# Attention and gather-scatter experts on eight cores: later x loads, 4 KB result runs, third block's operands on GpSimd, one normalisation per head

## What was changed

- The scheduler's model has a spill (`x_scratch<-xw`) land 25 us later than before for blocks 0 to 2 and 15 us later for the others. The real spill isn't changed; the place of the next load of x in SyncE's queue is. A unit of the output projection is open to the scheduler only once its x load has been placed.
- The ReLU writes `inr` in another order of groups: a tile of 128 rows holds, for each of four experts, every second group instead of 32 groups in a row, so that two groups' results of 1024 bf16 each are neighbours in DRAM. A pair of stores of 512 KB in 2 KB runs becomes one of 1 MB in 4 KB runs; the reads keep runs of 8 KB, with a stride of 128 KB between partitions instead of 64 KB.
- `spread_out` for the third block of a batch (`pmc` into `pr`) is done by GpSimd; the model's cost is 0.7 us instead of 0.5.
- A head's normalisation is one reciprocal of 4 columns and one multiplication of 512 columns over both banks, instead of two of each.

```diff
@@ -211,7 +211,7 @@
     x2T = [sb(f"x2T{i}", 512, BF16) for i in range(4)]
     lg = sb("lg", 512, F32)
     gm = sb("gm", 16, F32)
-    rc = [sb(f"rc{i}", 2, F32) for i in range(2)]
+    rc = [sb(f"rc{i}", 4, F32) for i in range(2)]
     bst = [sb(f"bst{i}", 12, F32) for i in range(6)]
     bag = [sb(f"bag{i}", 2, F32) for i in range(6)]
     rsd = [sb(f"rsd{i}", 4, F32) for i in range(6)]
@@ -535,14 +535,14 @@
         count["head"] += 1
         slot = k % 3
         assert k < 3 or ptn_free[slot] is not None
-        for hb in range(2):
-            ra = P.dve(lambda e, hb=hb: e.reciprocal(rc[hb], view(PV[hb], 128, (132, 2))), [rc_free[hb], t],
-                       cost=0.17)
-            rc_free[hb] = P.dve(lambda e, hb=hb: e.tensor_tensor(
-                view(pTn[slot], hb * 256, (128, 2), (1, 128)), view(PV[hb], 0, (132, 2), (1, 128)),
-                view(rc[hb], 0, (1, 2), (0, 128)), ALU.mult), [ptn_free[slot], ra], cost=0.45)
-            free[4 + hb] = rc_free[hb]
-        ptn_tok[(n, h)] = (slot, rc_free[1])
+        i = k % 2
+        ra = P.dve(lambda e: e.reciprocal(view(rc[i], 0, (2, 2), (1, 2)), view(X, 128, (512, 2), (132, 2))),
+                   [rc_free[i], t], cost=0.17)
+        rc_free[i] = P.dve(lambda e: e.tensor_tensor(
+            view(pTn[slot], 0, (256, 2), (128, 2), (1, 128)), view(X, 0, (512, 2), (132, 2), (1, 128)),
+            view(rc[i], 0, (2, 2), (1, 2), (0, 128)), ALU.mult), [ptn_free[slot], ra], cost=0.75)
+        free[4] = free[5] = rc_free[i]
+        ptn_tok[(n, h)] = (slot, rc_free[i])
         ptn_free[slot] = None
         chain["T"].append(Unit(0.0, lambda: n == 0 or (n - 1) in at_free, lambda: [ptn_tok[(n, h)][1]],
                                lambda: unit_t(n, h)))
@@ -621,6 +621,8 @@
             x2f_tok[(LAST, tl)] = t2
             return
         spill_tok[(s, tt)] = P.dma("gpsimd", dx2[s, tt * 128: tt * 128 + 128, :], buf, f"d_sp{t4}", [t2])
+
+        P.when[spill_tok[(s, tt)]] += 25.0 if n < 3 else 15.0
         xw_free[t4] = spill_tok[(s, tt)]
         when_reached([xw_free[t4]], lambda: load_x(n + 1, t4))
 
@@ -633,11 +635,11 @@
 
     pmc_free = {}
 
-    def spread_out(dst, src, off, after):
-
-        return P.dve(lambda e: e.tensor_tensor(
+    def spread_out(dst, src, off, after, put=None):
+
+        return (put or P.dve)(lambda e: e.tensor_tensor(
             view(dst, 0, (128, 4), (1, 128)), view(src, off, (0, 4), (1, 128)),
-            view(msk, 0, (1, 4), (0, 128)), ALU.mult), [const_tok["msk"]] + list(after), cost=0.5)
+            view(msk, 0, (1, 4), (0, 128)), ALU.mult), [const_tok["msk"]] + list(after), cost=0.7)
 
     def gate_half(n, part):
         bt = BATCH[n]
@@ -726,7 +728,7 @@
         operand = pmd + [pr[i // 2][:, i % 2 * 512: i % 2 * 512 + 512] for i in range(4)] + x2T
         ready = {k: pmt_tok[blocks[k]] for k in (0, 1, 3)}
         for i in range(4):
-            ready[2] = spread_out(operand[8 + i], pmc, i * 128, [pmt_tok[blocks[2]], pr_free[i // 2]])
+            ready[2] = spread_out(operand[8 + i], pmc, i * 128, [pmt_tok[blocks[2]], pr_free[i // 2]], P.pool)
         pmc_free[s] = ready[2]
 
         def gather(c, k, pair):
@@ -792,9 +794,11 @@
                     free[r] = v
                     relus = []
                     for b in range(4):
+
                         dst = bass.AP(inr.tensor, inr.offset + 32 * b * inr.ap[0][0] + r * 2048 + b * 32,
-                                      [[inr.ap[0][0], 32], [128, 16], [1, 32]])
-                        src = tmp[b * 32: b * 32 + 32, r * 512: r * 512 + 512].rearrange("p (a g) -> p a g", g=32)
+                                      [[inr.ap[0][0], 32], [256, 8], [128, 2], [1, 32]])
+                        src = bass.AP(tmp.tensor, tmp.offset + 32 * b * tmp.ap[0][0] + r * 512,
+                                      [[tmp.ap[0][0], 32], [64, 8], [1, 2], [2, 32]])
                         if b < 3:
                             relus.append(P.act(lambda e, dst=dst, src=src: e.activation(
                                 out=dst, in_=src, func=AF.Relu), [zero[r], v], cost=0.63))
@@ -868,12 +872,11 @@
                 inr_free[s] = t
 
             def store():
-                for half in range(2):
-                    rps_tok[(s, rr)] = P.dma(
-                        "sync", bass.AP(drp.tensor, drp.offset + (half * 4096 + rr * 256) * 1024,
-                                        [[1024, 128], [128 * 1024, 2], [1, 1024]]),
-                        view(rpn[k], half * 1024, (2048, 2), (1, 1024)),
-                        f"d_rps{k}", scat_done.get(s - 1, []) + evs)
+                rps_tok[(s, rr)] = P.dma(
+                    "sync", bass.AP(drp.tensor, drp.offset + 8 * rr * 65536,
+                                    [[2048, 128], [4 * 65536, 2], [1, 2048]]),
+                    rpn[k].rearrange("p (a d) -> p a d", a=2),
+                    f"d_rps{k}", scat_done.get(s - 1, []) + evs, size=1048576)
                 rpn_free[k] = rps_tok[(s, rr)]
                 if rr == 15:
                     for tt in range(4 if s < LAST else 10):
@@ -890,7 +893,7 @@
 
     def load_rpe(s, tt):
         i = rpe_place(s, tt)
-        src = bass.AP(drp.tensor, drp.offset + (tt // 8 * 4096 + tt % 8 * 4) * 1024, [[32768, 128], [1, 4096]])
+        src = bass.AP(drp.tensor, drp.offset + tt * 4096, [[65536, 128], [1, 4096]])
         rpe_tok[(s, tt)] = P.dma("sync", rpl[i], src, f"d_rpe{i}",
                                  all_stored(s) + [rpe_free[i]] + u_free[s], size=1048576)
 
@@ -973,7 +976,7 @@
         qb = n % NQB
         if 0 < n <= NB:
             chain["WO"] += spread(
-                [(lambda: (n - 1, 7) in at_tok and len(wo_tok) == 4, lambda t4=t4: [at_tok[(n - 1, 7)], xw_tok[(n - 1, t4)]],
+                [(lambda t4=t4: (n - 1, 7) in at_tok and len(wo_tok) == 4 and (n - 1, t4) in xw_tok, lambda t4=t4: [at_tok[(n - 1, 7)], xw_tok[(n - 1, t4)]],
                   lambda t4=t4, hf=hf: unit_wo(n - 1, t4, hf)) for t4 in range(4) for hf in range(2)],
                 n + 0.01, n + (0.35 if qb == 0 else 0.20))
             chain["GATE"] += spread([(lambda: (n - 1, 3) in x2b_tok, pre, go) for go, pre in gate_units(n - 1)],
```

## The program it belongs to

```python
q = (x @ Wq + bq).reshape(B, T, 8, 128) + pe          # 8 heads, one shared K and V
k, v = split(x @ Wkv + bkv); k = k + pe
attn = softmax(causal(q k^T / sqrt(128))) v            # per head
x = layernorm(x + concat(attn) @ Wo)
# experts: rows in groups g of 32; 128 experts (32 x 4 sets)
logits = x @ Wc + bc + tie                             # tie: 0 to 1e-6 over a group
perm = (logits == max over the 32 rows of a group)     # each expert picks one row per group
permuted = perm^T x                                    # gather
inner = relu(permuted W1 + b1)                         # 1024 -> 32, per expert
result = perm (inner W2 + b2)                          # 32 -> 1024, scattered back
x = layernorm(x + result)
```

## Where the time went without the edit

| what | value |
|---|---|
| median of 3 runs | 1826.83 us (1825.36 to 1935.43) |
| profiled execution | 1834.76 us |
| its span, slowest core (2) | 1833.2 us; the 8 cores 1795.7 to 1833.2 us |
| granted TensorE clock, mean of each core | 0.947 to 0.953 |
| PE busy | 1535.1 us (84%) |
| VectorE (DVE) busy | 1138.6 us (62%) |
| ScalarE (ACT) busy | 986.9 us (54%) |
| GpSimd (POOL) busy | 523.0 us (29%) |
| DMA | 383.18 MB in 120965 packets, mean 209 GB/s |

### Profiler output for the unedited kernel

How to read it: one execution, slowest core, us unless ns; L and a number is a source line. 1 busy time by engine, 2 the same in 40 slices (tenths; PEclk the granted TensorE clock), 3 DMA queues, 4 the chain that set the end, 5 groups by cost and what they waited for, 6 DMA issues and landing times.

```text
span 1833.2 us, 36120 instructions; the slowest of 8 cores (1795.7 to 1833.2 us)
## 1 busy us (share of the span) xinstructions
PE 1535.1 (84%) x15030; PEld 831.1 (45%) x15296; DVE 1138.6 (62%) x2302; ACT 986.9 (54%) x1416; POOL 523.0 (29%) x906
## 2 busy tenths in 40 slices
PE   4899999899979988888987989878997999776633
PEld 2465666535535555434544645433553646322100
DVE  1565444787555657886654565887655565776745
ACT  3554656376847536265764725357574847156500
POOL 1144040304012154701203062530302134730046
PEclk9999999999999999999999999999999999889855
DMA  8999992436566698943748597953647679868997
GB/s 206 222 137 150 152 199 36 158 119 168 176 195 205 212 296 251 276 153 99 230 140 228 190 259 272 268 202 140 179 150 201 218 227 341 269 233 280 345 271 308
DMA packets 120965, 383.18 MB, mean 209 GB/s; under 512 B 10000, under 2 KB 29488, under 8 KB 107616
## 3 DMA queue, kind: packets, MB, share of 16 engines
q1 hardware_dynamic: 84096, 282.10, 48.8%
q0 software_dynamic: 36560, 97.70, 23.6%
q10 hardware_dynamic: 144, 1.05, 0.2%
HBM read 281.19 MB, written 148.90 MB: 235 GB/s over the span
## 4 chain that ended last, share of the span: by engine, by line
PE 59%; DMA 18%; DVE 10%; ACT 5%; issue 4%; POOL 2%; SPq 2%; POOLq 0%; another core or an unknown queue 0%; DVEq 0%; ACTq 0%
PE X L522 11%; PE X L418 10%; PE S L494 9%; PE X L597 7%; PE X L737 7%; DMA xTb<-xT 5%; DMA rp_scratch<-rpn 5%; DMA rpe<-rp_scratch 4%; PE X L854 3%; PE S L761 3%; ACT pr L501 3%; DVE pTn L541 2%; SPq L95 2%; PE X L456 1%; DMA y<-x2f 1%
## 5 line engine op out<-in xcount | busy, mean ns | idle before, releaser
L501 ACT ACTIVATE pr<-S 128x1024 bf16<-128x1024 f32 (+2 forms) x640 | 563.3, 901 | 322.2 <-PE S L494 316.1
L522 PE MATMUL X<-vS,pr 128*128 128x129 bf16 x4352 | 363.1, 220 | 27.0 <-DVE pTn L541 24.3
L522 PEld LDWEIGHTS X<-vS,pr 128*128 128x128 bf16 x4352 | 286.0, 98 | 148.1 <-DVE pTn L541 54.4
L494 PE MATMUL S<-qT,kT 128*128 128x512 bf16 (+3 forms) x1188 | 321.3, 345 | 12.3 <-DVE e1tmp L787 4.7
L405 ACT CAST rpn<-X 128x512 bf16<-128x512 f32 x280 | 162.2, 590 | 152.5 <-PE X L854 106.7
L597 PE MATMUL X<-w_o,atT 128*128 128x512 bf16 x969 | 231.2, 383 | 9.5 <-ACT rpn L405 5.5
L418 PE MATMUL X<-xTb,w_q 128*128 128x512 bf16 x843 | 202.3, 385 | 7.0 <-ACT atT L405 1.9
L405 ACT CAST gq<-X 128x512 bf16<-128x512 f32 x270 | 153.2, 588 | 95.5 <-PE X L737 70.4
L406 DVE CAST gq<-X 128x512 bf16<-128x512 f32 x242 | 163.9, 689 | 34.6 <-PE S L761 10.6
L425 DVE SCALAR_TENSOR_TENSOR qT<-X,bq_s,pe_s 128x512 bf16<-128x512 f32 x116 | 86.9, 749 | 120.5 <-PE X L418 120.4
L854 PE MATMUL X<-w2s,inr 128*128 128x512 bf16 x358 | 128.2, 382 | 33.2 <-ACT rpn L405 11.0
(11 more groups left out here) (137 smaller groups left out, 1959.6 us busy)
## 6 DMA issues: line engine op xcount, KB each, us to landing
rp_scratch<-rpn SPq DMA_DIRECT2D x128, 512.0 KB, 5.7
rpe<-rp_scratch SPq DMA_DIRECT2D x56, 1024.0 KB, 11.7
xw<-x SPq DMA_DIRECT2D x64, 512.0 KB, 8.1
w1s<-cw SPq DMA_DIRECT2D x32, 1024.0 KB, 6.0
x_scratch<-xw POOLq DMA_DIRECT2D x60, 512.0 KB, 8.4
x2f<-x_scratch SPq DMA_DIRECT2D x52, 512.0 KB, 7.3
y<-x2f POOLq DMA_DIRECT2D x52, 512.0 KB, 9.7
w2s<-cw SPq DMA_DIRECT2D x48, 512.0 KB, 4.7
```

Source lines behind the costliest of these rows:

```text
L494: t = P.pe(lambda e, kc=kc, q0=q0, col=col, w=w, slot=slot: e.matmul(S[sl][:, col: col + w], kT[slot][:, (kc % 4) * 128: (kc % 4) * 128 + ...
L501: ex = P.act(lambda e: e.activation(out=pr[pl][:, 0: width], in_=S[sl][:, 0: width], func=AF.Exp, bias=-CSHIFT, scale=SCALE), [pr_free[pl] ...
L522: t = P.pe(lambda e, kc=kc, q0=q0, col=col, sub=sub, c0=c0, slot=slot: e.matmul(PV[sub // 2][:, c0: c0 + 129], pr[pl][:, col + sub * 128 - ...
```

## On the chip

New time over old: 0.9958, so close to no change.

The changed kernel takes 1819.53 us (median of 21 runs), the kernel before 1828.59 us (median of 21, taken beside them). The ratio is 0.9958, 95% interval 0.9942 to 0.9973: 7.7 us less, between 5 and 11. Forecast were 29 us. The profiled execution took 1818.1 us, its slowest core 1816.6 us. (The executions of a program on eight cores in which one die had a lower clock are left out of all ratios.)

A forecast was written before the change was run, and what follows sets the result against it. Bounds: TensorE in attention, waiting at head ends for VectorE to empty both banks; DMA in the tail and at some block starts. Terms of minus 13, 6, 7, 1 and 2 sum to minus 29: 1799 us, 8 in 10 between 1770 and 1829.

The forecast's parts named there:

- within 2%: Whole kernel: the class in which the time stays within 2% of before, chance 0.63; faster by over 2% had 0.31, slower 0.06.
- Third block's operands: Start of four expert phases: 2.9 us of VectorE operations go to GpSimd, slower but covered by blocks before; half returns, minus 6 us.
- Normalisation: Attention, each head's end: one pair of operations takes 0.85 us, not 1.16; 0.15 counted for half to three quarters of heads, minus 13 us.
- Stores in 4 KB runs: Waits for stores, 88 us of the chain: 4 KB gains half the way from 344 to 398 GB/s, 8%, minus 7 us.
- fewer issues: SyncE's queue: fewer store issues there, minus 1 us.
- x later: Waits for x^T at some block starts: the load moves within the same traffic, perhaps late for the residual addition, minus 2 us.
- The way to the other side: Late x costs 15 blocks some 4 us each, doubled-stride reads cost the tail 10; with half the gains 1880 us; slower: 0.06.

## Afterwards

### Why the prediction was wrong

The change made the kernel 7.7 us faster (ratio 0.9958, 0.9942 to 0.9973), where 29 us were forecast. The time, 1819.53 us, is within 1770 to 1829, and "within 2%" was the likeliest class; the sum was nearly four times too large. The main cause: the step that moves the third block's operands to GpSimd was given minus 6 us and costs some 7.6, which is 13.6 of the 21 us missed. The whole change with these operands left on VectorE took 1808.27 us against 1826.24 for the kernel before, 15.3 us less.

- **Third block's operands: the step that failed.** The prediction said "GpSimd will be slower, but the blocks before cover it. Half returns". Three things were wrong. First, in the first three expert phases there was little to win: together they took 174.9 us before and 174.0 after. Secondly, in the last phase GpSimd works through layer norms of the scatter, 3.8 us a row, and the four operations (4.0 us) stand behind them in its queue and start only after the last row. TensorE stands for 10.2 us (mean of 8 cores) before the first gather that needs them, against 5.9 in the kernel before and 3.2 with VectorE making them in all phases and the rest of the change in place. With VectorE making them in the last phase alone the ratio to before is 0.9925 instead of 0.9958. Thirdly, the changed cost of 0.7 us in the scheduler's model, together with the later x, moved other units, which the prediction didn't look at: one scatter unit more is left over when the attention ends before the second and the third expert phase. From the end of one expert phase to the start of the next, both stretches together, the kernel took 718.7 us; with that cost at 0.5 us and GpSimd still in all phases 712.7, and the ratio is 0.9927. That GpSimd's part as a whole costs time is clear of noise (0.07 to 0.77%); how it divides between the queue and the order is open. The two kernels that have the same order on TensorE and differ by the engine alone are 0.11% apart (-0.30 to 0.52%), so the queue's own price isn't settled. On the speed the Trainium skill, in "GPSIMD Engine Reference", section "4.1 Engine selection", has GpSimd about 2 times slower than VectorE for elementwise operations with two inputs; here the medians are 1036 and 681 ns, 1.5 times, and the measurement decides. The speed wasn't the loss: 4 times 0.35 us is 1.4 us, the queue in front of it more.
- **Normalisation: right in size, wrong in place.** Forecast minus 13 us; alone it took 1817.43 us against 1826.24, minus 10.6 (ratio 0.9942, 0.9905 to 0.9978). The durations were met (861 ns for a head, 850 forecast). But the argument was the wait at a head's end, and that didn't shrink: weight loads waited 54.4 us in all before, 56.6 with it alone, in 67 waits instead of 106. One operation frees both banks at once, so the first bank comes free later than before. In the traces the gain lies in the three blocks that hold most of the second expert layer, 320.9 instead of 335.9 us: there TensorE's waits for banks behind other work became shorter. How much of it is VectorE's shorter work and how much the new order of units stays open. That the size came near is in part luck.
- **Stores in 4 KB runs: nearly right in size, the rate over-priced.** Forecast minus 7, and 1 for fewer issues; alone minus 5.1 (ratio 0.9972, 0.9956 to 0.9988). "4 KB should gain half" of the difference between 344 and 398 GB/s, 8%, was read from two stretches that differ in more than the piece: one stores, the other reads. In the last batch's store stretch, over eight cores, a packet of 2048 bytes took 98 ns and one of 4096 bytes 186 ns, 5% more bytes per ns, and the stretch was 1 us shorter. On the slowest core of each kernel it was 100 and 206 ns, no gain. Where the whole 5.1 us come from isn't isolated; the tail was 3.0 us shorter in the profiled execution with the stores alone.
- **x later: about nothing by itself,** as forecast (minus 2). Normalisation and stores alone sum to 15.7 us, both together with the later x to 15.3. In the company of GpSimd's part it isn't harmless: the scatter unit that is left over in the whole change isn't there when x is asked for as early as before, and from phase to phase that kernel took 711.6 instead of 718.7 us. Its ratio is 0.9936 (0.9908 to 0.9964); that it is some 4 us better than the whole change is within the noise.
- **The way to the other side** that was named, a late x and a doubled stride of the reads, didn't come: the stretch from the last store to the last read was 67.7 us after, 69.4 before. The risk lay where no price had been put.

The sum by the experiments: minus 10.6, minus 5.1, about 0, plus 7.6 make minus 8.1 us; measured minus 7.7.

### What to carry to other kernels

Before work moves to an engine that looks idle, look at what stands in that engine's queue at that very moment: GpSimd was 30% busy over the span and full just where the operands were wanted, and what waited for them was the engine that sets the pace. Where a cost model orders the instructions when the program is built, a changed cost is a change of its own: compare the order at the seams between phases, measure from seam to seam so that moved work isn't counted as lost, and time the order apart from the move. Two such changes can meet: here neither the later x nor the changed cost left a unit over, both together did. A rate taken from another kind of transfer is a poor price for a transfer; compare packets of the same kind, and on all cores, for the slowest core alone showed no gain here and all eight together 5%.

### What the runs showed of the hardware

- In the last batch's store stretch, with the DMA engines 0.99 busy before and 0.95 after (mean of 8 cores), packets of 2048 bytes took 98 ns and packets of 4096 bytes 186 ns: 21.0 and 22.1 bytes per ns.
- Reads in 8192-byte packets in the stretch behind it took 399 ns a packet before (388 to 413 by core) and 391 ns after (361 to 421), with the stride between partitions doubled from 64 to 128 KB: no difference beyond the spread of the cores, one execution each.
- VectorE's reciprocal out of PSUM took 158 ns for 2 columns and 170 for 4, so two more columns added 12 ns; the multiplication out of PSUM had 424 ns for 256 columns and 691 for 512.
- The time that TensorE spent at the lower clock was 180 us of the span before and 197 after (mean of 8 cores): 10.6 us of the difference lie in the two short stretches before the second and third expert phases, where the clock had stayed at the upper level before.
